# Two blocks of an expert-choice FFN made one, its looped experts written out

**Profiler page.** How to read it: one execution, slowest core, us unless ns; L and a number is a source line. 1 busy time by engine, 2 the same in 40 slices (tenths; PEclk the granted TensorE clock), 3 DMA queues, 4 the chain that set the end, 5 groups by cost and what they waited for, 6 DMA issues and landing times. The chain is left out here.

```text
span 1208.6 us, 19899 instructions
## 1 busy us (share of the span) xinstructions
PE 1031.1 (85%) x6860; PEld 943.5 (78%) x6860; DVE 821.1 (68%) x2033; ACT 498.2 (41%) x1028; POOL 541.0 (45%) x593
## 2 busy tenths in 40 slices
PE   7887899659999999999996998998998996448682
PEld 5687899538899999999995888998898994148672
DVE  3598888775667667666645888768868774548651
ACT  3343455233434333334222544544544552227551
POOL 2166678692010010010002655655656672248986
PEclk9898999959999999999997998998998998769986
DMA  9000000040220220220200000000000004538654
GB/s 267 0 1 1 1 1 1 2 139 1 70 70 1 71 70 0 70 69 1 71 1 5 1 1 1 1 1 1 0 0 1 1 1 150 183 114 220 144 118 48
DMA packets 49437, 57.54 MB, mean 48 GB/s; under 512 B 5000, under 2 KB 45520, under 8 KB 49360
## 3 DMA queue, kind: packets, MB, share of 16 engines
q1 hardware_dynamic: 43216, 48.15, 12.6%
q0 software_dynamic: 6144, 8.39, 4.1%
HBM read 43.95 MB, written 12.58 MB: 47 GB/s over the span
## 5 line engine op out<-in xcount | busy, mean ns | idle before, releaser
L84 POOL TENSOR_TENSOR wait_carry<-one 128x1 f32<-128x1 f32 x169 | 63.1, 377 | 335.1 <-DVE f0.xn L1155 149.1
L1089 ACT ACTIVATE f0.hid<-bank,f0.b 128x512 f32<-128x512 f32 x128 | 88.3, 690 | 231.3 <-PE bank L966 229.2
L983 PE MATMUL bank<-f0.w_hi,f0.h_hi 128*128 128x256 f32 x512 | 146.3, 286 | 0.0
L983 PE MATMUL bank<-f0.w_hi,f0.h_lo 128*128 128x256 f32 x512 | 143.1, 279 | 0.0
L983 PE MATMUL bank<-f0.w_lo,f0.h_hi 128*128 128x256 f32 x512 | 142.9, 279 | 0.0
L1174 DVE CAST f0.h_hi<-f0.hid 128x512 fp32r<-128x512 f32 x128 | 55.9, 437 | 124.5 <-ACT f0.hid L1089 124.2
L726 POOL TENSOR_TENSOR a1.ex<-a1.ex,a1.rc 128x616 f32<-128x616 f32 x64 | 78.0, 1219 | 135.5 <-DVE a1.rc L630 135.4
L966 PE MATMUL bank<-f0.xT_hi,f0.w_hi 128*128 128x512 f32 x256 | 101.8, 397 | 8.5 <-DVE f0.w_lo L1168 8.5
L732 POOL TENSOR_TENSOR a1.pT_lo<-a1.pT,a1.pT_hi 128x640 fp32r<-128x640 f32 x64 | 101.4, 1584 | 3.8 <-ACT a1.pT L561 3.8
L966 PE MATMUL bank<-f0.xT_hi,f0.w_lo 128*128 128x512 f32 x256 | 102.0, 398 | 0.0
L966 PE MATMUL bank<-f0.xT_lo,f0.w_hi 128*128 128x512 f32 x256 | 101.5, 397 | 0.0
(11 more groups left out here) (252 smaller groups left out, 3187.6 us busy)
## 6 DMA issues: line engine op xcount, KB each, us to landing
stage<-f_w SPq DMA_DIRECT2D x16, 1024.0 KB, 6.2
f1.raw<-f_w SPq DMA_DIRECT2D x48, 256.0 KB, 3.4
x_res<-x_in SPq DMA_DIRECT2D x4, 1024.0 KB, 11.4
xn_rows<-f1c.xn SPq DMA_DIRECT2D x4, 1024.0 KB, 5.1
out<-x_res SPq DMA_DIRECT2D x4, 1024.0 KB, 11.1
stage<-a_wqT SPq DMA_DIRECT2D x1, 1024.0 KB, 7.0
stage<-a_wo SPq DMA_DIRECT2D x1, 1024.0 KB, 9.5
a0.w_next<-a_wk SPq DMA_DIRECT2D x1, 768.0 KB, 8.2
```

What stands on the lines that cost most here:

```text
L84: ins = engine.tensor_tensor(spare, self.one[:], self.one[:], ALU.mult)
L983: mm = pe.matmul(y_of(i, t), ht[:, i % RING, bass.ts(t, P)], w2_of(wt, j, f), start=(f == 0 and n == 0 and t % 2 == 0), stop=(f == FT - 1 ...
L1089: act.activation(hid[:, i % 2, :], h_bank[i % 2][:], ACT.Gelu, bias=b1[:, j, f:f + 1]).then_inc(gelu_done, 1)
```

**Old kernel.**

| | us |
|---|---|
| median of 3 runs (lowest, highest) | 1208.86 (1206.84, 1212.59) |
| span of the profiled execution | 1208.6 |
| start of this stage's first operation on VectorE | 1011.62 |
| busy in 1140 to 1160 (20 us): GpSimd, TensorE, VectorE, ScalarE | 18.07, 13.94, 11.51, 11.09 |
| granted TensorE clock in 1060 to 1080, and in 1140 to 1160 (1.00 is full) | 0.50, 0.91 |

**Task.**

```python
def _L1_ffn_ref(x, Wg, bg, w1, b1, w2, b2, w3, b3):      # K = 64
    ...
    logits = jnp.einsum('bsd,de->bse', x, Wg) + bg        # B, S, D, E = 4, 1024, 256, 16
    probs = jax.nn.softmax(logits, axis=-2)
    pv = jnp.transpose(probs, (0, 2, 1))
    vals, idx = jax.lax.top_k(pv, K)
    bidx = jnp.arange(B)[:, None, None]
    tok = x[bidx, idx]
    ...
    h = jax.nn.relu(jnp.einsum('bekd,edo->beko', tok, w1) + b1b)
    h = jax.nn.relu(jnp.einsum('bekd,edo->beko', h, w2) + b2b)
    h = jnp.einsum('bekd,edo->beko', h, w3) + b3b
    out = h * vals[..., None]
    outputs = jnp.zeros((B, S, O), x.dtype).at[bidx, idx].add(out)
    return outputs
x = x + _L1_ffn_ref(_layernorm(x, axis=-1), ...)
```

**Change tried.** The two blocks become one, so engines pass from routing to experts one by one. GpSimd normalises 12 of the 32 tiles. The weights of the first four experts are split ahead of the experts (before: two), the raw ones landing in a buffer that earlier stages used. In the merge the row numbers are computed first, straight into the integer tile, and gathers start on them; the weights follow, with ScalarE making the spread copies of maxima, sums and values. The 16 experts are written out, all waits are constants, `wait_apart` and the small per-expert copies are gone, and gathers run six experts ahead in eight buffers (before: three ahead in four). A layer starts on the high parts of its input and waits for the low parts after eight of twelve products; ScalarE computes ReLU twice from PSUM (rounded, and full) instead of once with a copy.

```diff
--- before.py
+++ after.py
@@ -1354,501 +1354,449 @@
...
+    XR, FETCH = 8, 6
+    HB = B * E1
+    TB = 4
+    ROUNDS = K1 // 8
+    POOL_TILES = (2, 5, 7)
...
+        def reach(engine, semaphore, count):
+            if count > 0:
+                engine.wait_ge(semaphore, count)
+        def raw(e):
+            return pr.stage[:, (e % 2) * WC:(e % 2) * WC + WC]
...
+        with ExitStack() as early:
+            xn = early.enter_context(nc.sbuf_tensor("f1.xn", [P, B * NT, D], F32))
+            xT = early.enter_context(nc.sbuf_tensor("f1.xT", [P, 2, KD, S], F32))
...
+        xg = sb("xg", [P, XR, Q, D])
...
+        xg_in = [sem(f"xg_in{s}") for s in range(XR)]
...
+        def wait_weights(engine, e):
+            if e < R:
+                engine.wait_ge(w_lo_pool, e + 1)
+            else:
+                engine.wait_ge(w_lo_dve, e - R + 1)
...
+            def load_weights(e):
+                if e >= 2:
+                    wait_weights(sp, e - 2)
+                for n, w in enumerate((w1_in, w2_in, w3_in)):
+                    sp.dma_start(raw(e)[:, bass.ts(n, KD * D)].rearrange("p (c o) -> p c o", c=KD),
+                                 w[e].rearrange("(c p) o -> p c o", p=P)).then_inc(raw_in[e % 2], 16)
...
+            for e in range(2):
+                load_weights(e)
+            for b in range(B):
+                wait_xn(sp, (b + 1) * NT - 1)
+                sp.dma_start(xn_dram[b * S:(b + 1) * S, :].rearrange("(t p) d -> p t d", p=P),
+                             xn[:, b * NT:(b + 1) * NT, :]).then_inc(xn_sent, 16)
+            for b in range(B):
+                sp.dma_start(y_out[b].rearrange("(t p) d -> p t d", p=P),
+                             pr.x[:, b * NT:(b + 1) * NT, :]).then_inc(x_written, 16)
+            for e in range(2, E1):
+                load_weights(e)
...
+            def logits(b):
+                pe.wait_ge(xT_copied, (b + 1) * NT)
+                cols = slice(0, 2 * E1) if b % 2 else slice(E1, 3 * E1)
+                for kd in range(KD):
+                    for half in range(NCK):
+                        rows0 = HB * half + 2 * E1 * (b // 2)
+                        mm = pe.matmul(lg_bank[rows0:rows0 + 2 * E1, :], wg[:, kd, cols],
+                                       xT[:, b % 2, kd, bass.ts(half, CHK)], start=(b % 2 == 0 and kd == 0),
+                                       stop=(b % 2 == 1 and kd == KD - 1), skip_group_check=True)
+                mm.then_inc(logits_done, 1)
+            def turn_wide(bank, at, n):
+                return pe.transpose(bank[:, bass.ts(at, P)], wide[:, n, :], pr.ident[:])
+            def turn(e):
+                pe.wait_ge(xg_in[e % XR], (e // XR + 1) * 16 * Q)
+                reach(pe, in_lo, e - 1)
+                for kd in range(KD):
+                    for q in range(Q):
+                        mm = pe.transpose(in_bank[e % 2][:, kd * GT + q * P:kd * GT + q * P + P],
+                                          xg[:, e % XR, q, bass.ts(kd, P)], pr.ident[:])
+                mm.then_inc(in_T, 1)
...
+            def layer(e, n):
+                hi_ready, lo_ready = (in_hi, in_lo) if n == 0 else (h_hi[0], h_lo[0])
+                if n == 0:
+                    wait_weights(pe, e)
+                pe.wait_ge(hi_ready, e + 1)
+                reach(pe, h_lo[n], e - 1)
+                dst = h_bank[n][e % 2]
+                ah, al = a_hi(n, e), a_lo(n, e)
+                first = True
+                for m in range(KD):
                     for kd in range(KD):
+                        wh, wl = weights(e, n, kd, m * P, m * P + P)
+                        for w in (wh, wl):
+                            pe.matmul(dst[:, bass.ts(m, GT)], w, ah[:, bass.ts(kd, GT)], start=first, stop=False,
+                                      skip_group_check=True)
+                            first = False
+                pe.wait_ge(lo_ready, e + 1)
+                for m in range(KD):
                     for kd in range(KD):
+                        wh, _ = weights(e, n, kd, m * P, m * P + P)
+                        mm = pe.matmul(dst[:, bass.ts(m, GT)], wh, al[:, bass.ts(kd, GT)], start=False,
+                                       stop=(kd == KD - 1), skip_group_check=True)
+                mm.then_inc(h_done[n], 1)
...
+            logits(B - 1)
+            pe.wait_ge(wide_act, 2)
+            for n in (2, 3):
+                mm = turn_wide(sums_bank, n - 2, n)
+            mm.then_inc(wide_turned, 1)
+            pe.wait_ge(wide_act, 4)
+            turn_wide(choice_bank, 1, 1)
+            pe.wait_ge(wide_idx, 2)
+            turn_wide(choice_bank, 0, 0).then_inc(wide_turned, 1)
+            turn(0)
+            for s in range(E1 + 2):
+                if s + 1 < E1:
+                    turn(s + 1)
+                if s < E1:
+                    layer(s, 0)
+                if 1 <= s <= E1:
+                    layer(s - 1, 1)
+                if s >= 2:
+                    last_layer(s - 2)
...
+            def relu(e, n):
+                act.wait_ge(h_done[n], e + 1)
+                reach(act, h_done[1] if n == 0 else y_done, e - 1)
+                act.activation(a_hi(n + 1, e), h_bank[n][e % 2][:], ACT.Relu, bias=bias[:, n, e:e + 1]).then_inc(h_hi[n], 1)
+                reach(act, h_lo[n], e - 1)
+                act.activation(act_f(n, e), h_bank[n][e % 2][:], ACT.Relu, bias=bias[:, n, e:e + 1]).then_inc(relu_done[n], 1)
...
+            split_weights(0)
+            act.wait_ge(nmax_done, 1)
+            act.activation(ex[:], lg[:], ACT.Exp, bias=nmax[:], accum_out=tot[:]).then_inc(exp_done, 1)
+            act.activation(wide[:, 2, :], nmax[:].to_broadcast([P, P]), ACT.Copy).then_inc(wide_act, 1)
+            act.wait_ge(exp_done, 1)
+            act.activation(wide[:, 3, :], tot[:].to_broadcast([P, P]), ACT.Copy).then_inc(wide_act, 1)
+            for e in range(1, R):
+                split_weights(e)
+            act.wait_ge(vals_done, ROUNDS)
+            for half in range(2):
+                at = slice(HB * half, HB * half + HB)
+                way = slice(None, None, -1) if half else slice(None)
+                act.activation(wide[at, 1, :].rearrange("p (a k) -> p a k", a=2),
+                               vals[at, way].unsqueeze(1).to_broadcast([HB, 2, K1]), ACT.Copy).then_inc(wide_act, 1)
+            act.wait_ge(args_done, 3)
+            act.activation(e_val[:], e_arg[:], ACT.Exp).then_inc(exp_done, 1)
...
+            for s in range(E1 + 1):
+                if R <= s + 1 < E1:
+                    split_weights(s + 1)
+                if s + 1 < E1:
+                    input_hi(s + 1)
+                if s < E1:
+                    relu(s, 0)
+                if s >= 1:
+                    relu(s - 1, 1)
...
+            then(dve.tensor_scalar(lg[:], lg_bank[:], bg[:, 0:1], None, ALU.add))
+            now = lg
+            for r in range(ROUNDS):
+                cols = bass.ts(r, 8)
+                dve.max(vals[:, cols], now[:]).then_inc(vals_done, 1)
+                dve.wait_ge(vals_done, r + 1)
+                if r == 0:
+                    dve.tensor_scalar(nmax[:], vals[:, 0:1], -1.0, None, ALU.mult).then_inc(nmax_done, 1)
+                ins = dve.max_index(idx[:, cols], vals[:, cols], now[:])
+                if r < ROUNDS - 1:
+                    ins = dve.match_replace(left[:], vals[:, cols], now[:], LOWEST)
                 then(ins)
+                now = left
+            for half in range(2):
+                at = slice(HB * half, HB * half + HB)
+                way = slice(None, None, -1) if half else slice(None)
+                dve.tensor_scalar(wide[at, 0, :].rearrange("p (a k) -> p a k", a=2),
+                                  idx[at, way].unsqueeze(1).to_broadcast([HB, 2, K1]), first_row[at, 0:1], None,
+                                  ALU.add).then_inc(wide_idx, 1)
+            dve.wait_ge(wide_turned, 2)
+            l_row, l_val = choice_bank[:, 0:HB], choice_bank[:, P:P + HB]
+            then(dve.tensor_copy(upper_s[:, 0:2, :],
+                                 choice_bank[:, 0:2 * P].rearrange("p (n h c) -> p n h c", n=2, h=2)[:, :, 1, :]))
+            u_row, u_val = upper_s[:, 0, :], upper_s[:, 1, :]
+            dve.tensor_tensor(pick[:], l_val, u_val, ALU.is_ge)
+            then(dve.tensor_tensor(diff[:], l_row, u_row, ALU.subtract))
+            then(dve.tensor_tensor(diff_picked[:], diff[:], pick[:], ALU.mult))
+            for half in range(2):
+                at = slice(K1 * half, K1 * half + K1)
+                def of_half(v):
+                    return v[at, :].rearrange("p (q h e) -> p q h e", q=Q, h=2)[:, :, half, :]
+                dve.tensor_tensor(rows[at, :, :], of_half(u_row), of_half(diff_picked), ALU.add).then_inc(choice_made, 1)
+            then(dve.tensor_copy(upper_s[:, 2:4, :],
...
+            dve.wait_ge(choice_made, 4)
+            input_lo(0)
+            for s in range(E1 + 2):
+                if R <= s + 1 < E1:
```

(41 more changed lines are left out.)

595 lines of the change are left out of this document (180 added, 415 removed).

**Forecast.** The end was taken as set by the first gather's start and GpSimd's rate through its indirect DMAs. First accumulation at 1086 instead of 1094, plus 13 us over 15 experts, made 20 to 22 us off: 1187 us, range 1172 to 1200.

**After the run.** New time over old: 0.9844, so faster.

The changed kernel took 1191.8 us (median of 4 runs, 1191.06 to 1192.81) against 1210.72 us of the kernel before, run beside it: ratio 0.9844, interval 0.9808 to 0.9881, or 18.9 us less. The profiled executions have spans of 1190.8 and 1208.6 us. Of these 17.8 us, 1.1 lie ahead of the stage, where nothing was changed.

| part of the stage, us | before | after | difference |
|---|---|---|---|
| first normalisation to bias on the logits | 28.57 | 21.42 | -7.15 |
| to the first gather | 28.09 | 25.39 | -2.70 |
| to the first accumulation | 26.18 | 21.23 | -4.95 |
| accumulation q = 0 of expert 0 to that of expert 10 | 80.56 | 77.51 | -3.05 |
| expert 10 to expert 15 (no gathers between) | 21.82 | 23.35 | +1.53 |

The account below looks back on a forecast made before the run.

Parts of the forecast that it names:

- two terms: The head, with the first accumulation at about 1086 instead of 1094, and the rate, another 13 us over 15 experts.
- The time from the top-64 to the first gather: Merge: some 3.5 us of work instead of 9.4, no block boundary; with one operation less before, gathers start about 7 us earlier.
- The filling of the pipeline: Start of the expert part: the layers' earlier start hides behind GpSimd's head and rate, so no gain was counted for it.
- The rate: GpSimd in the expert part: without 39.2 us of one-element operations, 6.2 us per expert against about 7, 13 us off.
- second bound on an expert: Accumulations on one q: 1.65 us of issue plus 3.9 us until landed, 5.6 to 6.1 us per expert.
- The strongest way to the other side: Expert part: both q's accumulations land one after the other, 8.4 us per expert, ending near 1224; slower was given 0.04.

**Why the prediction was right, and where its reasons were not.**

The stage got 16.7 us shorter. Of this, 7.15 us were gained until the logits were ready, 2.7 from there to the first gather, 6.5 from the first gather to the last expert's accumulation, and 0.4 behind it. The largest part, the logits, comes from an order of products that the forecast had put at nothing. The forecast of 1187 us (1172 to 1200) held with 1191.8 measured, but its two terms were mis-sized in opposite directions: it put the first accumulation 8 us earlier, and it came 14.8 us earlier within the stage (68.0 us after the first normalisation instead of 82.8); it took 13 us from the first accumulation to the last, and 1.5 were gained there. That the sum fits is in part luck.

**The time from the top-64 to the first gather.** The forecast saw the row numbers made first and the block boundary gone, and took some 7 us from this and a shorter operation ahead of the top-64. Measured from the bias on the logits to the first gather it was 2.7 us. The mechanism was right: where nothing collided, with the weights of experts 2 and 3 split inside the pipeline of experts again, the same stretch took 21.1 us instead of 28.1, 7.0 us less. In the changed kernel GpSimd makes the subtractions of those splits just when VectorE copies the picked indices, and the two copies take 4.9 us instead of 0.6. The forecast had not looked at what else the change put at that time.

**The logits, which the forecast left out.** They were ready 21.4 us after the first normalisation instead of 28.6. The cause is an order that looked like bookkeeping: a sequence's products are made at once, so that products for different output partitions (32 columns of the array each) follow each other with no transpose between. Eight passes over 512 columns took 1.91 us, where four took 1.90 before. With eight passes in a row sent to the same partitions they took 3.62 us, near the old rate, and the logits were ready 6.1 us later, 5.0 of it in the products themselves. That GpSimd normalises 12 of the 32 tiles is no rival: before the change VectorE had already waited 18.1 us for TensorE when the logits came. The Trainium skill, TensorEngine Tiling (Array Packing), section Key Properties, says that different tiles of the array can load weights and multiply in parallel; these numbers agree. The order of the two depths and the two halves within a sequence made no difference (1.92 us).

The faster logits and the collision belong together: with the products slowed again the bias came 6.1 us later, the collision was gone, and the stage took 181.3 us, 1.0 more than with the change. So of 7.2 us gained in the logits some 4 were lost at the index copies.

**The filling of the pipeline.** The forecast said that the earlier start of the layers hides behind GpSimd. From the first gather to the first accumulation 4.95 us were gained, and there GpSimd has time to spare: in the changed kernel it waits 6.24 us for the first expert's result. That result was complete 20.4 us after the first gather instead of 24.1; the other 1.2 us come from GpSimd's own order, since before the change it was still issuing the seventh expert's gathers when the result was there. These gathers now come behind the first accumulation, so that part of what is gained here is paid back there. Splitting experts 2 and 3 ahead is worth about 1.6 us (22.8 us without, 21.2 with). Some 2 us more were not taken apart: the layers' start on the high parts and the second ReLU from PSUM are candidates.

**The rate, where the forecast failed.** It took 39.2 us of busy time of one-element GpSimd operations as time to be had, 6.2 us for each expert and 13 us in all. Measured were 7.75 us for each expert while gathers run, 8.42 before. Put back alone, these operations were busy for 42.5 us and cost 5 to 7 us in the time; experts then stood 8.41 us apart again, and the first gather to the last accumulation took 128.8 us, as before the change (128.6), against 118.6 to 122.1 in the five kernels without them that still split all weights. So their removal was worth some 5 to 10 us, not 39 and not 13; and as ten experts' gathers instead of nine now follow the first accumulation, only 1.5 us were gained between the first accumulation and the last.

Two things were misread. First, busy time of neighbours on one engine overlaps: in the profile such an operation begins some 0.5 us before the issue ahead of it has ended and replaces a gap of 0.30 us. Second, the operations were long (676 ns on average for one element; 0.2 us when undisturbed) in part because they stood in for a wait that stays: once they are gone, the DMA issues lengthen, accumulations from 1648 to 1861 ns. That wait is VectorE's: a 1.76 us subtraction that makes the low parts of an expert's weights holds up most GpSimd issues that meet it (14 of 20 in the changed kernel), up to 3.04 us instead of 1.6. With these subtractions left out, experts were 6.51 us apart, the sum of four issues and four gaps, and the time fell to 1181.4 us. So GpSimd is still the limit while gathers run, and with both the one-element operations and VectorE's subtractions out of its way the experts come near the forecast's 6.2 us. The distance is not one number, though: with the same expert code it was 7.06 to 7.80 us in five kernels; that this comes from how the two engines' work falls beside each other is probable, not shown. The forecast also took a few tenths for the gaps, where four gaps of 0.30 us are 1.2.

The forecast's second bound on an expert, 5.6 to 6.1 us for the order of accumulations on one q, added 1.65 us of issue to 3.9 until landing. The landing time was read from the chain of work, where it counts from the start of the issue (3.86 us), so the issue is in the sum twice; among the changed kernel's last experts the next accumulation on the same q started 4.61 us after the one before. It was not the limit while gathers ran.

The Trainium skill, GPSIMD Engine Reference, section Key points, says that GpSimd shares its SBUF interfaces with VectorE and contends with VectorE instructions that read two SBUF inputs or use a two-port mode. VectorE's subtractions read two, and the trace agrees with its 3.04 us issues. The collision at the index copies shows that VectorE can be the one that waits; these copies read one SBUF tensor each, and no run here shows whether they used a two-port mode.

**The strongest way to the other side**, accumulations that land one after the other and cost 8.4 us an expert, did not come: with nothing but bare issues the experts followed at 6.5 us, and at 4.6 to 4.7 us on average where no gathers lay between. The 8.42 us of the kernel before are near that figure by chance; they went with the one-element operations.

**What to carry to other kernels.**

Before removing short operations for their busy time, look at their starts and ends beside their neighbours': an operation that begins before the one ahead has ended, and lasts three times its undisturbed length, may be hiding a gap or a wait that will in part only move. Work that is pulled ahead into an idle engine should be laid beside what the other engines do at that moment: four experts split ahead instead of two won 1.6 us later and cost 4.3 us at once. Narrow products for different output partitions are worth issuing in a row. And before a stretch is called faster, count the work in it on both sides: one expert's gathers moved across a boundary here and hid most of a gain.

**What the runs showed of the hardware.**

- Products of 32 output columns ran beside each other when they followed directly and went to different partitions: 1.91 us for eight passes of 512 columns against 3.62 us to the same partitions. Eight to one place followed by eight to another took 5.37 us, so the overlap reached only partly across groups of eight.
- VectorE and GpSimd delayed each other both ways: two VectorE copies of 64x128 took 4.89 us instead of 0.57 to 0.60 beside GpSimd's two-input subtractions, and a GpSimd issue of an accumulating DMA took 3.04 us instead of 1.6 beside a VectorE subtraction. Not every pair did: a search for the next maxima kept its 0.69 us beside the same GpSimd subtractions, and 6 of 20 issues that met a VectorE subtraction were not held.
- Two indirect DMA issues in a row on GpSimd stood 0.30 us apart in nearly every pair; with a one-element operation between, that operation mostly began before the first issue had ended, by the profile, and left 0.15 to 0.17 us. An accumulating DMA landed 3.86 us after the start of its issue in the tail.
- The unchanged part ahead of the stage ended between 1002.5 and 1012.4 us in the eight profiled executions, more than most effects here; only lengths within the stage could be compared.
